# A GRU and an RK4 integrator on one core: the last piece of a chunk's projection made one step later, the reset product kept in SBUF, another launch order

**Profile.** How to read it: one execution, slowest core, us unless ns; L and a number is a source line. 1 busy time by engine, 2 the same in 40 slices (tenths; PEclk the granted TensorE clock), 3 DMA queues, 4 the chain that set the end, 5 groups by cost and what they waited for, 6 DMA issues and landing times.

```text
span 933.9 us, 55350 instructions
## 1 busy us (share of the span) xinstructions
PE 912.4 (98%) x23824; PEld 870.1 (93%) x23824; DVE 876.8 (94%) x2350; ACT 675.4 (72%) x1657; POOL 364.5 (39%) x506
## 2 busy tenths in 40 slices
PE   8999999999999999999999999999999999999787
PEld 6889999999999999999999999999999999999774
DVE  5999999999999999999999999999999999999997
ACT  4857777777777777777777777777777777766653
POOL 0034434443443444444344344344444334423431
PEclk9999999999999999999999999999999999999999
DMA  9201111101101101111110110111000000000000
GB/s 347 71 9 42 55 32 32 37 27 39 32 26 38 32 27 38 32 35 29 38 32 27 38 32 26 38 32 32 27 15 26 26 19 23 27 21 21 26 15 13
DMA packets 29331, 35.80 MB, mean 38 GB/s; under 512 B 3616, under 2 KB 27936, under 8 KB 28960
## 3 DMA queue, kind: packets, MB, share of 16 engines
q1 hardware_dynamic: 29088, 32.27, 10.8%
HBM read 23.87 MB, written 8.39 MB: 35 GB/s over the span
## 4 chain that ended last, share of the span: by engine, by line
PE 91%; DVE 5%; issue 2%; ACT 2%; DMA 0%; DVEq 0%; ACTq 0%
PE ps_rk L357 36%; PE ps_gi L411 24%; PE ps_rz L357 18%; PE ps_n L357 9%; PE ps_gi L437 2%; PE ps_rk L437 1%; DVE q L739 1%; DVE ps_own L785 1%; ACT ps_act L615 1%; ACT th_hi L619 1%; DVE ps_own L739 0%; DVE ps_own L742 0%; DVE th_lo L739 0%; PE ps_own L437 0%; PE ps_act L437 0%
## 5 line engine op out<-in xcount | busy, mean ns | idle before, releaser
L615 ACT ACTIVATE ps_act<-q 128x256 f32<-128x256 f32 x256 | 98.8, 386 | 160.9 <-DVE q L739 159.6
L411 PE MATMUL ps_gi<-xs_hi,wih_hi 128*128 128x256 f16 x672 | 183.2, 273 | 0.0
L411 PE MATMUL ps_gi<-xs_hi,wih_lo 128*128 128x256 f16 x672 | 183.2, 273 | 0.0
L411 PE MATMUL ps_gi<-xs_lo,wih_hi 128*128 128x256 f16 x672 | 183.2, 273 | 0.0
L357 PE MATMUL ps_rk<-th_hi,cpl_lo 128*128 128x64 f16 x4096 | 161.6, 193 | 14.5 <-ACT th_hi L619 11.1
L357 PEld LDWEIGHTS ps_rk<-th_hi,cpl_lo 128*128 128x128 f16 x4096 | 144.0, 98 | 23.1 <-issue 18.3
L357 PE MATMUL ps_rk<-th_hi,cpl_hi 128*128 128x64 f16 x4096 | 161.4, 193 | 0.0
L357 PE MATMUL ps_rk<-th_lo,cpl_hi 128*128 128x64 f16 x4096 | 161.4, 193 | 0.0
L357 PEld LDWEIGHTS ps_rk<-th_lo,cpl_hi 128*128 128x128 f16 x4096 | 137.1, 98 | 0.1
L357 PEld LDWEIGHTS ps_rk<-th_hi,cpl_hi 128*128 128x128 f16 x4096 | 137.1, 98 | 0.0
L739 DVE SCALAR_TENSOR_TENSOR th_lo<-ps_act,th_hi 128x256 f16<-128x256 f32 x256 | 108.2, 422 | 21.6 <-ACT ps_act L623 20.7
(11 more groups left out here) (146 smaller groups left out, 2088.7 us busy)
## 6 DMA issues: line engine op xcount, KB each, us to landing
ring<-x_in SPq DMA_DIRECT2D x64, 128.0 KB, 2.3
out<-ring SPq DMA_DIRECT2D x64, 128.0 KB, 1.7
xs_raw<-x_in SPq DMA_DIRECT2D x60, 128.0 KB, 2.3
wih_raw<-wih_in SPq DMA_DIRECT2D x4, 768.0 KB, 7.4
whh_raw<-whh_in SPq DMA_DIRECT2D x4, 768.0 KB, 11.0
cpl_raw<-cpl_in SPq DMA_DIRECT2D x1, 1024.0 KB, 14.9
q<-cond_in SPq DMA_DIRECT2D x1, 128.0 KB, 2.0
h<-cond_in SPq DMA_DIRECT2D x1, 128.0 KB, 7.9
```

The source lines that it names most:

```text
L411: last = nc.tensor.matmul(ps.rearrange("p (j b) -> p j b", j=CHUNK), w[:, k, m * P:(m + 1) * P], v[:, :, k, :], start=(r == 0), stop=(r == ...
L615: nc.scalar.activation(th, q[:, s, :], ACT.Tanh).then_inc(th_ready, 1)
```

**Old kernel.**

- time, median of 3: 935.57 us
- profiled execution: its time, its span: 935.92 us, 933.9 us
- PE busy / weight loads: 912.4 us (98%) / 870.1 us
- DVE busy: 876.8 us (94%)
- ACT busy: 675.4 us (72%)
- POOL busy: 364.5 us (39%)
- granted TensorE clock, mean: 0.999
- chain that ended last: PE 91%, DVE 5%, issue 2%, ACT 2%

**Task.**

```python
# x: 64 sequences, 64 steps, 512 channels; cond: 64 x 512; all float32
def cell(h, x):                                  # GRU, 64 steps
    gi = x @ W_ih + b_ih                         # 512 -> 1536
    gh = h @ W_hh + b_hh
    r = sigmoid(i_r + h_r); z = sigmoid(i_z + h_z)
    n = tanh(i_n + r * h_n)
    return (1 - z) * n + z * h
x = x + scan(cell, cond, x)
def derivative(q, p, drive):                     # RK4, four stages a step, 64 steps
    dq = q - q**3 / 3 - p + drive + tanh(q) @ coupling.T + bias
    dp = EPSILON * (q + ALPHA - BETA * p)
x = x + scan(rk4_step_with_clip, (cond, cond), drive=x)   # DT = 0.01, q and p clipped to +-20
```

**Change tried.**

- The projection starts its steps at piece 17 instead of 18: piece 17 is no longer made in step 0, and step 59 makes one more piece. The last piece of a chunk is made in the step that reads it; there (t % 4 == 3) ScalarE stores it ahead of `gate_n`, and VectorE's `cell_n_in` moves from behind `stage_q(t, 0)` to behind `stage_base(t, 1)`.
- The product of reset gate and `ps_n` goes into `n_in` (SBUF), not into `part` (PSUM), and `stage_cube(t, 1)` waits for no `n_in` any more.
- The sizes of a chunk's x are summed over the partitions by one matmul with four columns, and VectorE takes the largest of the four; before, four one-column matmuls were added up.
- From step 1 on the first tanh of a step reads `q_raw`, ahead of the clip; the square waits for the clipped q. `scale_e1` moves to the step that reads it, `seed_e(t, 1)` behind `stage_cube(t, 0)`.
- At the start: cond is loaded behind the first part of W_ih, the warm-up matmuls on two banks move behind the first projection products, two of the four `split_cpl_lo` go ahead of the first reset product, and in step 0 `tanh(0, 1)` goes ahead of `gate_rz(1)`.

```diff
-    FIRST_PIECES = M3 + 6
+    FIRST_PIECES = M3 + 5
...
-        size_sums = ps_rk[1][:, 300:300 + T // CHUNK]
+        size_sums = ps_rk[1][:, 300:300 + T]
...
+        def sums_place(c):
+            return size_sums[:, CHUNK * c:CHUNK * (c + 1)]
+        def pieces_of(t):
+            return max(0, min(3, LAST_PIECE - first_piece(t))) if t > 0 else 0
...
         @block.sync
-            sp.dma_start(q[:, 0, :], cond_in).then_inc(cond_loaded, 16)
             for u in range(SLOTS):
                 sp.dma_start(ring[:, u, :], x_in[u, :, :]).then_inc(x_loaded[u], 16)
             for k in range(K):
                 sp.dma_start(raw_wih(k), wih_in[:, k, :]).then_inc(wih_loaded[k], 16)
+                if k == 0:
+                    sp.dma_start(q[:, 0, :], cond_in).then_inc(cond_loaded, 16)
...
         @block.tensor
-            def sum_over_partitions(sums, sizes, count):
-                for i in range(count):
-                    mm = nc.tensor.matmul(sums, ones[:, :], sizes[:, i:i + 1], start=False, stop=(i == count - 1),
-                                          skip_group_check=True)
-                mm.then_inc(size_summed, 1)
-            def sum_x_sizes(c, sums):
+            def sum_x_sizes(c):
                 pe.wait_ge(x_size_ready, CHUNK * (c - RAW_CHUNKS + 1))
-                sum_over_partitions(sums, x_sizes[:, CHUNK * c:CHUNK * (c + 1)], CHUNK)
+                nc.tensor.matmul(sums_place(c), ones[:, :], x_sizes[:, CHUNK * c:CHUNK * (c + 1)], start=False, stop=True,
+                                 skip_group_check=True).then_inc(size_summed, 1)
...
-            for bank in first_banks:
-                if bank is ps_act:
-                    pe.wait_ge(cube_ready, 1)
-                    pe.wait_ge(th_lo_ready, 1)
+            for bank in first_banks[0:4]:
                 keep_busy(bank[:, :], zeros, 1)
             keep_busy(ps_rz[:, :], zeros, 4)
-            keep_busy(ps_n[:, :], zeros, 4)
+            keep_busy(ps_n[:, :], zeros, 8)
...
                 for g in range(2 * K):
                     raw_piece(g, k, False)
+            pe.wait_ge(cube_ready, 1)
+            pe.wait_ge(th_lo_ready, 1)
+            keep_busy(ps_act[:, :], zeros, 1)
+            keep_busy(ps_own[:, :], zeros, 1)
...
                 coupling(t, 1)
                 stay_warm(t, 1)
-                if t == 0:
-                    raw_pieces(M3 + 5, 0, K)
...
         @block.scalar
             def tanh(t, s):
+                if t > 0 and s == 0:
+                    act.wait_ge(q_raw_ready, t)
+                    wait(act, cube_ready, 4 * t)
+                    nc.scalar.activation(th, q_raw[:, :], ACT.Tanh).then_inc(th_ready, 1)
+                    return
...
                     square(t, 0)
-                if more_cells:
+                    scale_e1(t)
+                if t > 0 and more_cells:
                     gate_rz(t + 1)
-                if more_gates:
+                if t > 0 and more_gates:
                     seed_rz(t + 2)
                 tanh(t, 1)
                 tanh_hi(t, 1)
                 square(t, 1)
+                if t == 0:
+                    gate_rz(1)
+                    seed_rz(2)
+                if more_pieces and t % CHUNK == CHUNK - 1:
+                    store_gi(first)
                 if more_cells:
                     gate_n(t + 1)
                     gate_z(t + 1)
-                if more_pieces:
+                if more_pieces and t % CHUNK != CHUNK - 1:
                     store_gi(first)
...
         @block.vector
             def cell_n_rh(u):
-                nc.vector.scalar_tensor_tensor(out=part, in0=rz[:, 0:KB], scalar=1.0, in1=ps_n[:, 0:KB],
+                wait(dve, n_gate_ready, u)
+                nc.vector.scalar_tensor_tensor(out=n_in[:, :], in0=rz[:, 0:KB], scalar=1.0, in1=ps_n[:, 0:KB],
                                                op0=ALU.add, op1=ALU.mult).then_inc(n_rh_ready, 1)
...
             stage_y(0, 0)
+            split_cpl_lo(0)
+            split_cpl_lo(1)
             cell_n_rh(0)
             cell_n_in(0)
-            split_cpl_lo(0)
+            split_cpl_lo(2)
...
-            split_cpl_lo(1)
+            split_cpl_lo(3)
             dve.wait_ge(h_ready, 1)
             dve.wait_ge(rk_start_ready, 1)
             tt(e1_raw[:, :], e1_raw[:, :], h[:, :], ALU.add, e1_raw_ready)
-            split_cpl_lo(2)
             split_h_lo(0)
-            split_cpl_lo(3)
...
-                if more_cells:
+                late = t % CHUNK == CHUNK - 1
+                if more_cells and not late:
                     cell_n_in(t + 1)
...
                 stage_base(t, 1)
+                if more_cells and late:
+                    cell_n_in(t + 1)
                 stage_b(t, 1)
                 stage_q(t, 1)
```

More of the change, by code:

```diff
@@ L91, in gru_rk4_kernel @@
         x_sizes = sb("x_sizes", [P, T], BF16)
+        x_bound = sb("x_bound", [P, T // CHUNK])
         x_pow2 = sb("x_pow2", [P, T // CHUNK])
@@ L193, in gru_rk4_kernel @@
         x_size_ready = sem("x_size_ready")
+        x_bound_ready = sem("x_bound_ready")
         size_summed = sem("size_summed")
@@ L368, in coupling @@
                     if s == 1 and sizes_chunk(t) is not None:
-                        c = sizes_chunk(t)
-                        sum_x_sizes(c, size_sums[:, c:c + 1])
+                        sum_x_sizes(sizes_chunk(t))
                 pe.wait_ge(th_hi_ready, 4 * t + s + 1)
@@ L415, in project, with split_ready @@
                         last.then_inc(gi_summed, 1)
+            def split_ready(g):
+                pe.wait_ge(wih_lo_ready, 2 * K)
+                pe.wait_ge(xs_hi_ready, CHUNK * (g // M3 + 1 - RAW_CHUNKS))
+                pe.wait_ge(xs_lo_ready, CHUNK * (g // M3 + 1 - RAW_CHUNKS))
             def keep_busy(ps, operand, count):
@@ L507, in step @@
                     gates_n(1)
-                if more_pieces and first < RAW_PIECES:
+                if more_pieces and first + 2 < RAW_PIECES:
                     raw_pieces(first, 0, 6)
+                elif more_pieces and first < RAW_PIECES:
+                    raw_pieces(first, 0, K)
                 elif more_pieces:
[L511 to L514, removed]
+                    split_ready(first + pieces_of(t) - 1)
+                    project(first, 0, min(18, pieces_of(t) * 3 * K))
                 coupling(t, 1)
                 stay_warm(t, 1)
-                if t == 0:
-                    raw_pieces(M3 + 5, 0, K)
-                if more_pieces and first < RAW_PIECES:
+                if more_pieces and first + 2 < RAW_PIECES:
                     raw_pieces(first, 6, 12)
-                elif more_pieces:
+                elif more_pieces and first < RAW_PIECES:
+                    split_ready(first + 2)
+                    project(RAW_PIECES, 0, (first + 3 - RAW_PIECES) * 3 * K)
+                elif pieces_of(t) == 3:
                     project(first, 18, 36)
@@ L621, in square @@
             def square(t, s):
+                if s == 0:
+                    wait(act, q_ready, 4 * t)
                 nc.scalar.activation(sq, q[:, s, :], ACT.Square,
@@ L718, in step @@
                 if t == 0:
-                    store_gi(M3 + 5)
                     split_wih_hi(3)
-                if more_pieces:
+                if pieces_of(t) > 1:
                     store_gi(first + 1)
@@ L725, in step @@
                 square(t, 3)
-                if more_pieces:
+                if pieces_of(t) > 2:
                     store_gi(first + 2)
@@ L731, in step @@
                     seed_e1(t + 1)
-                    scale_e1(t + 1)
             for t in range(T):
@@ L755, in cell_n_in @@
                     dve.wait_ge(gi_first_ready, FIRST_BANKS)
-                fma(n_in[:, :].rearrange("p (m b) -> p m b", b=B), part.rearrange("p (m b) -> p m b", b=B),
+                fma(n_in[:, :].rearrange("p (m b) -> p m b", b=B), n_in[:, :].rearrange("p (m b) -> p m b", b=B),
                     half_unscale[:, 0:1], gi[u // CHUNK % 2][:, 8:12, u % CHUNK, :], n_in_ready)
@@ L781, in stage_cube @@
                 dve.wait_ge(sq_ready, 4 * t + s + 1)
-                if s == 1:
-                    dve.wait_ge(n_in_ready, min(t + 2, T))
                 nc.vector.scalar_tensor_tensor(out=cube[:, :] if s == 0 else part, in0=sq, scalar=-OWN[s], in1=q[:, s, :],
@@ L798, in scale_x @@
                     dve.wait_ge(size_summed, c - RAW_CHUNKS + 1)
-                    nc.vector.tensor_scalar(power, size_sums[:, c:c + 1], 2.0 ** -60, 2.0 ** -14, op0=ALU.max,
+                    nc.vector.tensor_reduce(x_bound[:, c:c + 1], sums_place(c), AX.X, ALU.max).then_inc(x_bound_ready, 1)
+                    dve.wait_ge(x_bound_ready, c - RAW_CHUNKS + 1)
+                    nc.vector.tensor_scalar(power, x_bound[:, c:c + 1], 2.0 ** -60, 2.0 ** -14, op0=ALU.max,
                                             op1=ALU.mult).then_inc(x_scaling, 1)
@@ L1046, in step @@
                     stage_y(t, 0)
```

(4 more changed lines are left out.)

**Effect.** The kernel now needs 0.91% more time.

The changed kernel takes 943.34 us (median of 6, 942.35 to 945.99) against 935.51 us before (6 runs): 1.0091 times the time, 95% interval 1.008 to 1.0103, so 7.8 us or 0.9% slower. It lies above the range that was given (932.0 to 940.5).

A forecast was written before the change was run, and what follows sets the result against it. TensorE was taken to bound the kernel from step 1 until the projection runs out, the chain of stages the last steps. 935.6 - 2.6 - 1.2 - 1.5 + 0.5 + 6 = 936.8 us, given as 936.6, between 932.0 and 940.5.

The forecast's parts named there:

- What bounds the kernel: Step 1 until the projection runs out: TensorE is always busy; delays elsewhere count only when it stands.
- the late n_in: In 15 steps, one in four: n_in behind the base of stage 1 makes TensorE stand 0.4 us, 6 us in all.
- The path up to h: Steps with n_in moved: n_in from 401.34 to 401.82, n_gate to 402.26, h there at 404.75.
- the late tanh: ScalarE's tanh of stage 2, behind n_gate, z_gate and seed_n: late by 0.65 us, within the same stall.
- Start, -1.2 us: First reset product to first coupling: two cpl_lo splits of 0.7 us each leave VectorE's path; about 1.2 us remains saved.
- Size sums, -2.6 us: 13 full steps: four one-column matmuls become one, saving about 0.2 us each, 2.6 us.
- one more raw piece, +0.5: Full stretch: one piece made raw instead of split costs about 0.5 us, an estimate.
- First tanh ahead of the clip, -1.5 us at the end: Last steps, bound by the chain of stages: no wait for the clip saves 0.33 us in about 4.5 steps, 1.5 us.

**Why the prediction was wrong.**

It forecast 936.6 us, within 932.0 and 940.5, and found faster, no change and slower about equally likely; measured were 943.34 us, 7.8 us more than before. The main cause is n_in, made behind the base of stage 1 in one step of four: it brings h late to the gate matmuls, TensorE stands, and that costs 9.7 us where 6 were forecast. This step of the forecast named the mechanism and sized it too small. A second one, the clock, stood in no term of the sum and costs 1.3 to 2.6 us more, and a saving of 1.5 us in the last steps came to 0.3.

- **What bounds the kernel: right.** The forecast held that in the middle TensorE is busy without a gap and a delay elsewhere counts only where it makes TensorE stand. It did so in one step of four: step 27 takes 14.28 us where it took 13.69, while steps 28 and 29 stay at 13.7.
- **The main cause, the late n_in: mechanism right, size wrong.** The prediction took 0.4 us of standing for 15 steps, 6 us. Measured are 0.63 us on average in each of 14 steps, 8.9 us (steps 1 to 58 take 809.22 us with only n_in late and 800.34 us with it early), and 0.8 us in step 59. With the order of pieces and n_in put back and the rest of the change kept, the kernel takes 932.29 us; with n_in alone late again, 943.19 (10.9 us more, of which about 1.3 are a fall of the clock in most executions, by their mean clocks). Made one VectorE instruction earlier, n_in brought the changed kernel to 939.13 us, two instructions earlier to 936.64. The path up to h was forecast to the hundredth: n_in begins 1.28 us and h's end 4.69 us behind coupling 1 (401.34 and 404.75 against 400.06), and the trace after has the same two distances. What failed was the end of it. h_hi, ScalarE's high part of h, and its handover to TensorE were taken as 0.55 us and take 0.69 (h ends at 435.60, the gates start at 436.29). Then 0.1 us was taken off because VectorE's instructions ahead of n_in would come a little earlier, with n_in gone from among them. They do not: VectorE waits 0.24 us for ScalarE's square ahead of th_lo (the low part of tanh) of stage 1, which starts 0.05 us ahead of coupling 1 (430.86, 430.91) as it did before (0.06; 400.00, 400.06).
- **Does the late tanh add to the stall? Right that it does not.** With ScalarE's z gate and seed moved ahead of the n gate, the tanh of stage 2 came earlier, the delay of coupling 2 fell from 0.38 to 0.11 us, and the further delay of the gates behind it grew from 0.24 to 0.51; the time was 943.89 us, no better.
- **The clock: not in the sum at all.** Piece 17 had filled 1.8 us of TensorE's wait in step 0 between two couplings, where it cost nothing: coupling 2 comes 4.36 us behind coupling 1 with it and 4.35 without, in kernels with the rest of the change. Without it TensorE stood there for 2.0 us, and in step 59, where h and n_in are late with little other work, for 2.5 us. In both places the granted clock then went from its full level, 2.4 GHz, to 1.2 GHz, and the step took 1.3 us more from coupling 2 to its end (7.13 against 5.84 us, 7.19 against 5.85). With eight matmuls of no use in each gap the clock stayed whole and the kernel took 941.79 us. The forecast gave the moved piece a price of 0.5 us for being made elsewhere, and none for the gap that it left. The Trainium skill, "TensorE: Matmul & The Clock Gate", section "What's actually happening", says that the low clock is the default state and that activity releases it; the trace agrees, with 16 matmuls in 1.01 us behind the gap and 0.63 us with it filled.
- **Start, -1.2 us: about right, in part by luck.** The forecast saw two splits leave VectorE's path between the first reset product and the first coupling. That stretch took 5.64 us before (39.18 to 44.82) and takes 4.54 or 4.55 in all seven changed kernels, 1.1 us less. From there to coupling 2 they take 10.61 to 10.63 us where it was 10.41, so 0.2 us goes back: th_lo of coupling 1 now stops TensorE for 0.62 us. That leaves 0.9 us. With the piece back in step 0, that step ends at 59.87 us against 61.07, which looks like the whole 1.2, but the first reset product itself began between 38.51 and 39.90 us in kernels whose start is the same. In the change the fall of the clock takes the gain back: 61.80.
- **Size sums, -2.6 us, and one more raw piece, +0.5: near in sum, not by parts.** With n_in and the order of pieces put back, steps 1 to 58 take 2.46 us less than before, with no extra raw piece. The steps with a size sum from step 6 on bring 1.8 of this, 0.07 to 0.30 us each; step 2 brings none. The extra raw piece does not show in the changed kernel: step 3, which holds it, has 14.43 us with it and 14.43 without. But n_in is late in that step in both, and the piece can hide in TensorE's wait. With n_in two instructions earlier, steps 3 and 4 take 27.80 us against 27.49 for steps 27 and 28, so something like the 0.3 us between them may be its price.
- **First tanh ahead of the clip, -1.5 us at the end: wrong.** From step 60 to the last clip it brought 0.3 us in all (52.96 against 53.24 us), nearly all of it in the last step, which has 12.52 us against 12.76. Of steps 60 to 63 that is the only one in which TensorE waits for th_hi, the high part of tanh, in front of the first coupling. Here is its row in the kernel before, then in the kernel after:

```profile
919.21 0.63 PE L357 MATMUL ps_rk<-th_hi,cpl_lo 128*128 128x64 f16 x16 [0.77 <-ACT th_hi L619]
```

```profile
928.01 0.63 PE L367 MATMUL ps_rk<-th_hi,cpl_lo 128*128 128x64 f16 x16 [0.38 <-ACT th_hi L637]
```

In steps 60 to 62 TensorE comes to that coupling straight from the gate matmuls in both kernels. In step 61 VectorE also works without idle time from the clip ahead of it to q of stage 1: 2.95 us before (890.88 to 893.83) and 2.91 after (900.16 to 903.07). The tanh was 0.4 us earlier and nothing waited for it.

Put together from the runs: -0.9 at the start, -2.5 in the steps, -0.3 at the end, +8.9 and +0.8 for the late n_in, and one or two falls of the clock at 1.3 make 7.3 to 8.6 us; measured were 7.8.

**What to carry to other kernels.**

Where one engine is full, follow an operation that is moved later all the way to the instruction of that engine which reads its result, in rows of one step, with every handover as the rows show it, and take no allowance off: here 0.2 us of optimism was multiplied by 14. Two waits of the full engine in a row are not two costs; shorten the one in front and the one behind grows. And ask of work that is moved out of an engine's wait whether it cost anything there and whether it held the clock up: here the piece was free where it stood, and when TensorE stood for 2 us between couplings, the clock fell in three of four profiled executions and the matmuls behind it took 1.3 us more.

**What the runs showed of the hardware.**

- The same gap brings the clock down in one execution and not in another. TensorE's gap of 2.00 us in step 0 was followed by a fall in the profiled executions of three kernels: the change, the one with ScalarE's z gate and seed moved ahead, and the one with n_in two VectorE instructions earlier (coupling 2 to coupling 3 then took 4.9 to 5.0 us). In the kernel with n_in one instruction earlier it was not (3.55 us). In step 59 a gap of 2.48 us was followed by a fall in the change and by none in the kernel with n_in alone late; a gap of 2.20 us by a fall in the kernel with the z gate moved ahead and by none in the two with n_in earlier. Here are the wait of 2.00 us without a fall, and the stretch behind it:

```profile
55.05 0.63 PE L367 MATMUL ps_rk<-th_hi,cpl_lo 128*128 128x64 f16 x16 [2.00 <-ACT th_hi L637]
```

```profile
55.00:60.00 5.00, 4.95 (x169) 4.98 (x169) 4.92 (x17) 3.29 (x7) 1.34 (x2) 1.00 0.01 3
```

- So a kernel with such gaps has several times: the kernel with n_in two instructions earlier spread over 3.8 us (934.58 to 938.41 in ten executions), longest where its mean clock was lowest: 937.67 to 938.41 at 0.996, 934.58 and 935.30 at 1.000. The Trainium skill, "TensorE: Matmul & The Clock Gate", section "What's actually happening", says that the point at which the clock rises at a kernel's start differs from run to run of one kernel. Here a fall in the middle of the kernel does so too.
- In the changed kernel, from the end of ScalarE's h_hi to the first matmul that reads it are 0.15 us (436.14 to 436.29), and 0.14 from th_hi (434.51 to 434.65). The Trainium skill, "Perfetto Trace Analysis", section "Per-instruction lifecycle: what the profiler-reported window actually captures", says that the passing on of a semaphore lies outside the span that the profiler reports; this handover agrees.
- The first coupling of step 0 began between 43.06 and 44.44 us in the seven changed kernels, whose start is the same. The spread is there already at the first reset product (38.51 to 39.90). What moves it stays open; it is the reason why the start is compared from that product on, and not from the beginning of the span.
